# Every second load of the w2 pieces is issued from ScalarE's queue instead of GpSimd's

**Profiler page.** The page is one execution under the profiler, slowest core; times in us unless marked ns, Lnnn a source line. Parts: engine busy times, 40 slices in busy tenths (PEclk is TensorE's granted clock), DMA queues, the critical chain, the costliest instruction groups (busy, mean ns, idle before and its releaser), DMA issues.

```text
span 5769.0 us, 52301 instructions; the slowest of 8 cores (5697.3 to 5769.0 us)
## 1 busy us (share of the span) xinstructions
PE 4149.3 (72%) x18224; PEld 1848.6 (32%) x18224; DVE 1428.4 (25%) x2651; ACT 1747.2 (30%) x2240; POOL 434.7 (8%) x727
## 2 busy tenths in 40 slices
PE   1022297778778777887788778877888877987782
PEld 0012133333333333333333333323333333333331
DVE  2133212222121222121212332033321323123231
ACT  1011133433343333332323342233322333233330
POOL 1000000000000000001010100001000100010000
PEclk9999998889889888998899889988999999999896
DMA  5967653535445444548363944565456745483333
GB/s 81 112 107 101 118 166 107 177 122 157 128 130 156 122 121 131 171 117 196 111 189 117 219 132 144 158 124 157 139 151 143 209 110 175 130 215 125 120 113 116
DMA packets 371632, 810.03 MB, mean 140 GB/s; under 512 B 71080, under 2 KB 246440, under 8 KB 337584
## 3 DMA queue, kind: packets, MB, share of 16 engines
q0 software_dynamic: 226624, 409.01, 32.5%
q1 hardware_dynamic: 144752, 397.69, 21.1%
HBM read 930.36 MB, written 157.29 MB: 189 GB/s over the span
## 4 chain that ended last, share of the span: by engine, by line
PE 57%; ACT 18%; DVE 10%; DMA 9%; issue 5%; DVEq 1%; ACTq 0%; SPq 0%; POOL 0%; POOLq 0%
PE f_y L985 26%; PE f_h L924 23%; ACT L116 8%; DMA w1ring<-w1c 4%; ACT f_h L116 3%; DMA ln_x<-xfh 2%; PE a_kv L640 2%; PE a_kv L635 2%; DVE accf L116 2%; ACT a_bnt L116 1%; DVE ln_stg L116 1%; ACT a_bnp L116 1%; DMA o_x<-xown 1%; DVE a_bth L116 1%; DVE a_bph L116 1%
## 5 line engine op out<-in xcount | busy, mean ns | idle before, releaser
L924 PE MATMUL f_h<-f_xn,w1ring 128*128 128x512 bf16 x8192 | 1964.8, 399 | 878.7 <-ACT f_h L116 755.5
L985 PE MATMUL f_y<-f_w,f_h 128*128 128x512 bf16 x8192 | 1787.0, 380 | 55.6 <-DVE accf L116 50.8
L116 ACT ACT_TABLE_LOAD x432 | 554.3, 1283 | 3025.2 <-PE f_h L924 1492.2
L924 PEld LDWEIGHTS f_h<-f_xn,w1ring 128*128 128x128 bf16 x8192 | 813.2, 102 | 2017.6 <-issue 1199.7
L985 PEld LDWEIGHTS f_y<-f_w,f_h 128*128 128x128 bf16 x8192 | 801.7, 98 | 1034.4 <-issue 78.5
L116 ACT ACTIVATE f_h<-f_h,b_s 128x512 bf16<-128x512 f32 x1024 | 703.5, 687 | 763.3 <-PE f_h L924 737.3
L116 DVE SCALAR_TENSOR_TENSOR accf<-f_y,se_tm,accf 128x512 bf16<-128x512 f32 x224 | 168.2, 751 | 1286.2 <-PE f_y L985 1265.6
L116 DVE TENSOR_SCALAR a_tA<-a_bnp 128x512 f32<-128x512 f32 x64 | 27.3, 427 | 1608.5 <-ACT a_bnt L116 1608.5
L854 POOL DMA_DIRECT2D f_w<-w2c x512 | 275.8, 562 | 1702.6 <-PE f_y L985 1551.5
L416 PE MATMUL ln_tr<-ident_s,ln_xn 128*128 128x128 f32 x256 | 62.0, 423 | 392.6 <-DVE ln_xn L116 392.6
L116 DVE TENSOR_TENSOR_SCAN a_cb<-a_p,carries,consts 128x512 f32<-128x512 f32 x256 | 328.6, 1284 | 27.6 <-DVE a_p L116 1.4
(11 more groups left out here) (69 smaller groups left out, 1426.9 us busy)
## 6 DMA issues: line engine op xcount, KB each, us to landing
f_w<-w2c POOLq DMA_DIRECT2D x512, 512.0 KB, 5.6
w1ring<-w1c SPq DMA_DIRECT2D x256, 1024.0 KB, 6.6
w1c<-w POOLq DMA_DIRECT2D x64, 1024.0 KB, 18.5
w2c<-w POOLq DMA_DIRECT2D x128, 512.0 KB, 14.4
f_xn<-xnscr SPq DMA_DIRECT2D x32, 1024.0 KB, 13.9
a_wk<-wkc SPq DMA_DIRECT2D x64, 256.0 KB, 6.0
a_wv<-wvc SPq DMA_DIRECT2D x64, 256.0 KB, 6.5
ln_x<-xfh SPq DMA_DIRECT2D x16, 512.0 KB, 5.0
```

The source lines that it names most:

```text
L116: ins = fn(*a, **k)
L924: ins = t.matmul(hps[ctg % NHPS][:, 0:FCH], w1ring[:, slot * KT * W1CO + kt * W1CO + ct * P: slot * KT * W1CO + kt * W1CO + (ct + 1) * P], ...
L985: ins = t.matmul(yps[tt][:, 0:MMW], hsb[:, kc * FCH + tt * P: kc * FCH + (tt + 1) * P], w2ring[:, slot * KCG * MMW + k2 * MMW: slot * KCG ...
```

**Timings so far.**

| what | value |
|---|---|
| time, median of 2 runs | 6108.89 us (5924.13 and 6293.65) |
| the profiled execution's own time | 5770.53 us |
| its span on the slowest core | 5769.0 us (cores: 5697.3 to 5769.0) |
| granted TensorE clock, mean | 0.92 |
| TensorE matmuls busy | 4149.3 us, 72% |
| ScalarE busy | 1747.2 us, 30% |
| VectorE busy | 1428.4 us, 25% |
| GpSimd busy | 434.7 us, 8% |
| loads of w2 pieces, f_w | 512 of 512 KB, median 5.6 us from issue to landing |
| loads of w1 pieces, w1ring | 256 of 1 MB, median 6.6 us |
| casts w2c | 128, issued between 241.7 and 5110.5 us |

**Task.**

```python
xn = layernorm(x)                              # x: 4 x 4096 x 1024, f32
# attention: k, v = xn@Wk, xn@Wv; sin/cos of phases, cumulative sums over t,
#            multiplied back, scaled by 1/sqrt(t), then @ Wo
for e in range(8):                             # experts, D_FF = 4096
    h = gelu(x_flat @ w1[e] + b1[e], approximate=False)
    y = h @ w2[e] + b2[e]
    sel = expert_idx == e
    out = out + where(sel, expert_w, 0.0)[:, None] * y
x = x + attention(xn) + out
```

**Modification.** Of the w2 pieces, those with an odd number are issued from ScalarE's stream, with semaphores of their own, with the same two waits as before: for the slot (ten pieces back) and for the casts of the expert's w2. `ws` holds what ScalarE has already waited for, `wg` the same for GpSimd. `emit_w2_pieces(e, 0, ...)` stands at the start of each chunk, ahead of its first product and gelus, and `emit_w2_pieces(e, 1, ...)` behind the matmuls of the second product's first half.

```diff
--- before.py
+++ after.py
@@ -198,7 +198,9 @@
                "yxnf0", "yxnf1", "yout0", "yout1",
                "gsetup", "ywk0", "ywv0", "ywo",
                "gp0", "gp1", "gp2", "gp3", "gp4", "gp5", "gp6", "gp7",
-               "gp8", "gp9", "gcw0", "gcw1", "gcw2", "gcw3",
+               "gp8", "gp9",
+               "sp0", "sp1", "sp2", "sp3", "sp4", "sp5", "sp6", "sp7",
+               "sp8", "sp9", "gcw0", "gcw1", "gcw2", "gcw3",
                "yw10", "yw11", "yw12", "gcast", "gcastw"):
         D[nm] = Trk(es.enter_context(nc.semaphore("d_" + nm)), 16)
     wt, wvv, ws, wg, wy = Waiter(), Waiter(), Waiter(), Waiter(), Waiter()
@@ -834,24 +836,42 @@
             NCH = (NE * NFCH) if phases >= 4 else 0
             gpc = [0]
 
+            NPTOT = NCH * NH * NKCG
+
+            def w2piece_aps(up):
+                gi_n = up // (NH * NKCG)
+                hh_n = (up // NKCG) % NH
+                kcg_n = up % NKCG
+                e_n = gi_n // NFCH
+                slot_n = up % W2SLOTS
+                dst = bass.AP(w2ring, slot_n * KCG * MMW,
+                              [[W2SLOTS * KCG * MMW, P], [1, KCG * MMW]])
+                src = bass.AP(w2c,
+                              ((e_n * NH + hh_n) * NKCG + kcg_n) * P * KCG * MMW,
+                              [[KCG * MMW, P], [1, KCG * MMW]])
+                return e_n, slot_n, dst, src
+
             def emit_w2_pieces(e, hh, up0):
                 force_casts_until(lambda: tok_cast_w2[e])
                 for kcg in range(NKCG):
                     up = up0 + kcg
-                    slot = up % W2SLOTS
-                    dst = bass.AP(w2ring, slot * KCG * MMW,
-                                  [[W2SLOTS * KCG * MMW, P], [1, KCG * MMW]])
-                    src = bass.AP(w2c,
-                                  ((e * NH + hh) * NKCG + kcg) * P * KCG * MMW,
-                                  [[KCG * MMW, P], [1, KCG * MMW]])
-
-                    @block.gpsimd
-                    def _(g, e=e, up=up, slot=slot, dst=dst, src=src):
-                        if up >= W2SLOTS:
-                            wg.need(g, tok_t_w2free[up - W2SLOTS])
-                        wg.need(g, tok_cast_w2[e])
-                        tok_g_w2p[up] = D["gp%d" % slot].inc(
-                            g.dma_start(dst, src))
+                    e_n, slot, dst, src = w2piece_aps(up)
+                    if up % 2 == 0:
+                        @block.gpsimd
+                        def _(g, e=e, up=up, slot=slot, dst=dst, src=src):
+                            if up >= W2SLOTS:
+                                wg.need(g, tok_t_w2free[up - W2SLOTS])
+                            wg.need(g, tok_cast_w2[e])
+                            tok_g_w2p[up] = D["gp%d" % slot].inc(
+                                g.dma_start(dst, src))
+                    else:
+                        @block.scalar
+                        def _(s, e=e, up=up, slot=slot, dst=dst, src=src):
+                            if up >= W2SLOTS:
+                                ws.need(s, tok_t_w2free[up - W2SLOTS])
+                            ws.need(s, tok_cast_w2[e])
+                            tok_g_w2p[up] = D["sp%d" % slot].inc(
+                                s.dma_start(dst, src))
 
             SLOTS_TOTAL = max(1, NCH * (NCOB + NH))
             au_slot = [0]
@@ -1000,8 +1020,6 @@
                     gpc[0] += NKCG
                     if hh + 1 < NH:
                         emit_w2_pieces(e, hh + 1, gpc[0])
-                    elif gi + 1 < NCH:
-                        pass
 
                     for tt in range(NTT):
                         ttg = c * NTT + tt
```

**Outcome.** Slower: a run takes 4.1% more time than it did.

The changed kernel takes 1.0411 times the time of the kernel before (95% interval 1.0309 to 1.0512): 6013 to 6042 us against 5767 to 5770 us in the runs compared. That is 237 us more on 5770 us (5770 x 0.0411). Many executions of either kernel have one die at a lower clock and take longer (the medians of all are 5944 us before and 6425 us after); such times are left out of the comparison, and since cores 4 to 7 are so in the profiled execution after the change, the traces are read on core 2, whose span was 5746.7 us before and 6003.8 us after, 257 us more.

What follows compares the result with a forecast made beforehand. TensorE, paced by the experts' two products, was taken as the bound; 44 us at each of five experts (220 us) plus some 10 us at the third gave +230 us: 6340 us from 6109 us, range 5980 to 6480 us.

Steps and rivals of the forecast that it cites:

- The first step: Second product of the experts: hardly waits for w2 pieces (idle 55.6 us, 50.8 for evictions), so two queues free nothing.
- near zero for the issue time on ScalarE: Issuing the 256 moved loads on ScalarE costs near zero, as they mostly fall beside the second product.
- The size: Whole kernel: 44 us for each of five experts, 220 us, and some 10 us at the third: +230 us, 3.8%.
- burst of casts when the first product stands still: Expert starts: ScalarE waits for late w2 casts, 104 and 80 us before, sooner with weight loads stopped; taken as 55 us.
- head start of TensorE: Expert starts: with two PSUM buffers TensorE goes on for 16 matmuls, 3.6 us, taken off the wait.
- waits for w1 loads that go away: First product at expert starts: about 7 us of waits for contended weight loads, taken off each stall.
- added per start: Each of five expert starts: 55 us less the 3.6 us and about 7 us, that is 44 us.
- third expert, a burst of 3 casts: Start of the third expert: a short burst of late casts adds some 10 us.
- strongest way to be wrong: Expert starts: casts alone on the DMA engines done in 25 us, five times 14 us remain, about 6180 us; within 2%, chance 0.12.

**Why the prediction was right, and where it was off.**

**Main cause.** The moved loads carry a wait for all casts of the expert's w2, and in ScalarE's stream that wait stands ahead of the gelus of the expert's first chunk. At five expert starts (the fourth to the eighth) 14 casts are late, and ScalarE, which had been free, stood until they had landed; on core 2, TensorE's waits for ScalarE in these five first products were 28.2, 27.6, 28.6, 29.4 and 17.7 us and became 99.9, 90.4, 79.2, 77.9 and 69.9 us. With that wait added alone to the old kernel, and no load moved, the time was 1.0413 times that of before; the whole change measured 1.0411. With all loads moved and the casts finished in time it was 0.9987. The wait for the slot, which moved along too, cost nothing that shows: the 27 other chunks hold 216 of the 256 moved loads and together differ by less than 1 us.

**The first step**, that splitting the loads over two queues frees nothing because the second product hardly waits for them, held. On core 2 that product waited for VectorE's evictions, 52.3 us before and 52.1 us after, and not for pieces. The pieces on ScalarE's queue landed in 4.5 us (median) instead of 5.6 us, and nobody had been waiting for them. The Trainium skill, in "DMA: Bandwidth & Descriptors", section "Issuing engines are not separate DMA queues", says that initiating DMAs on several engines saves only the time a sequencer takes to initiate them. The trace agrees: outside the five starts the 27 other chunks together differ by less than 1 us, with half of the w2 loads on another queue. The same chunks bear out the prediction's near zero for the issue time on ScalarE.

**The size** (five stalls at expert starts, and a short one) was forecast as 230 us and measured as 237 us (5770 x 0.0411); the terms were less exact than their sum:

| term | forecast | measured, core 2 |
|---|---|---|
| burst of casts when the first product stands still, from the first cast to the first piece | 55 us each | 69.2, 59.5, 49.8, 46.6, 51.3: mean 55.3 |
| head start of TensorE, to be taken off | 3.6 us | 0: used up again by 1.8 us of DMA issue, 1.3 us of table load and 0.7 us of gelu behind the wait |
| waits for w1 loads that go away | 7 us each | 7.7 each (38.9 us before, 0.3 after in the five) |
| added per start | 44 us | 48.8 us (244 / 5) |
| third expert, a burst of 3 casts | +10 us | -2.7 us |

The agreement of the first row is luck. The prediction took seven w1 loads at 6.6 us, 46 us, off two bursts read before (104 and 80 us) and had 58 and 34 us, whose mean is 46; it then took 55 without a reason. The same two bursts, of the fourth and the seventh expert, went on core 2 from 105.9 and 80.4 us to 69.2 and 46.6, so that what came off was 37 and 34 us. With 46 us for the burst the same sum gives 187 us (5 x (46 - 10.6) + 10), 3.1%. The head start and the third expert's term were wrong in opposite directions, by 18 us too little and 13 us too much. A burst is 15 casts in the trace, the last regular one with the 14 late ones that the prediction counts.

TensorE's waits for ScalarE grew by 57.2 us a start ((417.3 - 131.5) / 5, from the values above), and less the 7.7 us that is 49.5 us, the 48.8 us of the table within a microsecond. One step failed outright, the third expert's. Its short burst cost nothing, because an attention unit held ScalarE at that place anyway. TensorE's wait was 13.7 us before and 15.4 us after. The timeline of TensorE at that place in the kernel before (start, length, instructions, idle before):

```profile
1911.44 8.80 PE L924 MATMUL f_h<-f_xn,w1ring 128*128 128x512 bf16 x31 [13.66 <-ACT f_h L116]
```

and in the changed kernel:

```profile
1933.32 9.63 PE L944 MATMUL f_h<-f_xn,w1ring 128*128 128x512 bf16 x31 [15.42 <-ACT f_h L116]
```

The prediction counted the burst as if nothing else filled the time. It took 14.2 us (first cast 1915.1, first piece 1929.3), and hid behind what was already being waited for.

**The prediction's strongest way to be wrong** had been that the casts, left alone on the DMA engines, would be done in 25 us. They took 46.6 us at least. In the longest burst the DMA engines were at a busy share of 1.01 (2549 to 2623 us) with hardly another transfer beside the casts: of 16 DMAs issued from 2549 to 2619 us 15 were casts.

In absolute time the forecast was 6340 us from a median of 6109 us, 3.8% above it; the measured ratio on that median would give 6360 us (6109 x 1.0411).

**What to carry to other kernels.**

A DMA moved to another engine's queue takes its waits along, and the engine's instructions behind it wait as well. Before moving one, list for each instance what it waits for and what follows it in the new stream: here 32 of the 256 moved loads, those in front of the gelus of an expert's first chunk, cost 3.5 of the 4.1 points. With these alone put back on GpSimd's queue the kernel took 1.0062 times the time of the one before. A wait that is harmless on an idle engine should go behind the work that does not need it (not tried here), or what it waits for should be made early (tried with the casts: 0.9987).

**What the runs showed of the hardware that had not been expected.**

With the weight loads stopped, the bursts of casts at the five starts were shorter by 32 to 43 us each, and not by the 46 us that seven loads at 6.6 us make: 15 casts took 47 to 69 us alone on the DMA engines and 80 to 106 us beside the first product (core 2), where at the fourth expert's start seven w1 loads of 1 MB went beside them.

TensorE's clock fell while it stood. From 2555 to 2618 us, where it ran no matmul, the granted clock was 0.51, which is the lower of its two levels (1.2 of 2.4 GHz), and the first 31 matmuls after it took 9.72 us, where 32 take 7.07 us at full clock, 2.65 us more: 13 of them started in the 5.3 us that the clock stayed at 0.50, and then it was 1.00. The stretches of core 2 in the changed kernel (columns as in the table of stretches: length, busy us and count of TensorE, weight loads, VectorE, ScalarE and GpSimd, granted clock, DMA share, GB/s):

```profile
2549.05:2622.64 73.59, 3.62 (x18) 1.50 (x17) 1.50 (x2) 2.03 (x3) 12.79 (x19) 0.55 1.01 120
2555.00:2618.00 63.00, 0.00 (x0) 0.00 (x0) 0.00 (x0) 0.00 (x0) 7.72 (x11) 0.51 1.09 120
2622.70:2628.00 5.30, 5.30 (x13) 1.80 (x14) 0.00 (x0) 1.26 (x2) 0.00 (x0) 0.50 1.01 377
2628.00:2632.30 4.30, 4.25 (x19) 1.76 (x18) 0.00 (x0) 2.21 (x3) 0.00 (x0) 1.00 0.99 392
```

The lower mean clock of the changed kernel (0.905 instead of 0.922 on core 2) is thus a result of the stalls and not their cause: outside the five first products it is 0.93 in both kernels, worked out from the tables of stretches. In a pause of 13.7 us in the kernel before the granted clock was 0.63 (1897.8 to 1911.4 us), and the 31 matmuls behind it took 8.80 us, so part of this price is paid after short pauses too.
